# Dropping the special ramp-up block of a software pipeline and moving its score matmuls one slot ahead

**Profile.** How to read it: one execution, slowest core, us unless ns; L and a number is a source line. 1 busy time by engine, 2 the same in 40 slices (tenths; PEclk the granted TensorE clock), 3 DMA queues, 4 the chain that set the end, 5 groups by cost and what they waited for, 6 DMA issues and landing times.

```text
span 3074.3 us, 72493 instructions
## 1 busy us (share of the span) xinstructions
PE 2874.0 (93%) x28542; PEld 2210.5 (72%) x28542; DVE 1924.1 (63%) x6596; ACT 1202.0 (39%) x2713; POOL 482.3 (16%) x615
## 2 busy tenths in 40 slices
PE   8788988999999999999999999978999858999998
PEld 4677457777777777777777777645666638999998
DVE  4444467777777777777777777465677654444444
ACT  1222232333433333343333433234555514555554
POOL 0665000000000000000000000012333212333333
PEclk9889998999999999999999999999999968999999
DMA  3323500101101010010101001111222132222222
GB/s 137 115 86 101 213 23 5 33 22 33 36 22 33 23 33 29 26 36 23 33 22 33 31 27 33 34 37 40 67 74 61 47 107 46 36 38 39 35 39 32
DMA packets 91874, 148.90 MB, mean 48 GB/s; under 512 B 19168, under 2 KB 74464, under 8 KB 88320
## 3 DMA queue, kind: packets, MB, share of 16 engines
q1 hardware_dynamic: 70944, 106.91, 10.5%
q0 software_dynamic: 20448, 37.32, 5.7%
q10 hardware_dynamic: 144, 0.03, 0.0%
HBM read 95.93 MB, written 48.27 MB: 47 GB/s over the span
## 4 chain that ended last, share of the span: by engine, by line
PE 86%; DVE 7%; ACT 2%; issue 2%; DMA 1%; another core or an unknown queue 1%; SPq 0%; POOLq 0%; DVEq 0%; ACTq 0%
PE ps L997 15%; PE ps L816 14%; PE ps L2047 8%; PE ps L1062 8%; PE ps L2062 8%; PE ps L1031 4%; PE ps L978 4%; PE ps L417 3%; PE ps L263 2%; PE ps L428 2%; PE ps L264 2%; PE ps L846 2%; PE ps L847 2%; PE ps L275 2%; PE ps L1539 1%
## 5 line engine op out<-in xcount | busy, mean ns | idle before, releaser
L816 PEld LDWEIGHTS ps<-arena 128*128 128x128 f32 x4096 | 537.6, 193 | 30.1 <-ACT arena L824 3.3
L997 PE MATMUL ps<-arena 128*128 128x256 f32 x2048 | 550.4, 392 | 1.9 <-DVE arena L1007 1.0
L816 PE MATMUL ps<-arena 128*128 128x128 f32 x4096 | 540.6, 276 | 2.9 <-ACT arena L824 2.9
L997 PEld LDWEIGHTS ps<-arena 128*128 128x128 f32 x2048 | 354.8, 190 | 163.5 <-issue 133.3
L824 ACT ACTIVATE arena<-ps 128x256 f32<-128x256 f32 x512 | 196.0, 383 | 546.5 <-PE ps L816 546.1
L1062 PE MATMUL ps<-arena 128*16 128x256 f32 x4096 | 271.5, 383 | 10.5 <-DVE arena L1092 9.9
L1780 POOL MEMSET arena<- 128x3072 f32 x1 | 2.7, 2659 | 1702.6 <-PE ps L997 1702.6
L2047 PE MATMUL ps<-arena 128*128 128x128 f32 x2272 | 267.7, 276 | 0.7 <-DVE arena L2119 0.7
L2047 PEld LDWEIGHTS ps<-arena 128*128 128x128 f32 x2272 | 261.7, 193 | 1.2 <-DVE arena L2119 1.1
L2062 PE MATMUL ps<-arena 128*128 128x256 f32 x1136 | 256.8, 379 | 0.0
L1083 DVE SCALAR_TENSOR_TENSOR arena<-arena 128x128 f32<-128x128 f32 x256 | 73.8, 288 | 281.4 <-ACT arena L1074 281.3
(11 more groups left out here) (286 smaller groups left out, 4739.1 us busy)
## 6 DMA issues: line engine op xcount, KB each, us to landing
xw_scratch<-arena SPq DMA_DIRECT2D x32, 512.0 KB, 2.7
arena<-xw_scratch SPq DMA_DIRECT2D x256, 64.0 KB, 2.7
arena<-in_W SPq DMA_DIRECT2D x16, 1024.0 KB, 5.2
arena<-ys_scratch SPq DMA_DIRECT2D x16, 512.0 KB, 5.0
xn_scratch<-arena SPq DMA_DIRECT2D x32, 129.0 KB, 2.7
arena<-in_xT SPq DMA_DIRECT2D x8, 512.0 KB, 8.8
arena<-in_kinT SPq DMA_DIRECT2D x1, 4096.0 KB, 17.0
arena<-in_xtb SPq DMA_DIRECT2D x32, 128.0 KB, 2.3
```

The source lines that it names most:

```text
L816: m = e.matmul(bank(b)[:, 128 * i:128 * i + 128], kin[:, k, 2 * jp + i, :], xcT[:, k, 128 * blk:128 * blk + 128], start=(k == 0), stop=(k ...
L997: m = e.matmul(bank(7)[:, 0:256], G[blk % 2][:, j, :], kout[:, j, :], start=(j == 0), stop=(j == 31))
```

**Old kernel.**

- median of 3 runs: 3074.69 us (3073.22 to 3076.07)
- profiled execution: 3076.07 us, span 3074.3 us
- TensorE (PE) busy: 2874.0 us, 93%
- VectorE (DVE) busy: 1924.1 us, 63%
- ScalarE (ACT) busy: 1202.0 us, 39%
- mean granted TensorE clock: 0.972
- granted clock, 450 to 460 us / 460 to 470 us: 0.75 / 0.50
- TensorE busy in 450 to 460 us: 1.96 of 10 us
- TensorE busy in 600 to 620 us: 20.00 of 20 us

**Task.**

```python
# product-key memory (layer 0), on 4096 rows, 32 blocks of 128
xn = (x - mu) * rsqrt(var + eps) * gamma + beta
sim = einsum('pbnhd,hkpd->pbnhk', q(xn), keys)     # "sim": folded into one matmul by Kc
s, i = top_k(sim, 8)                               # twice 8 of 64, per head
scores, pk = top_k(s_x + s_y, 8)                   # 8 of the 64 sums
o = einsum(inputs, key_in[idx])                    # done densely: "gdense", all 4096 keys
o = gelu(o) * softmax(scores)                      # scattered in by one-hot matmuls: "wgroup"
out = einsum(o, key_out[idx])                      # dense: "outmm"
# recurrence (layer 1): 256 steps over the rows above
a = xw_t + h @ Wh; c = sig(f) * c + sig(i) * tanh(g); h = sig(o) * tanh(c)
```

**Change tried.** The block of code after iteration -2 is left out on TensorE and ScalarE. All 16 projections of block 1 are done in iteration -1 (before: the last 8 only). The transposes of block 0 go to slot 14 of iteration -2, and the scores of block 1 to its slots 14 and 15; ScalarE gets the exp of block 0 and the normalisation of block 1 at place 5. In all iterations the two halves of sim go one slot ahead: the first into the slot of the transposes, the second into the one after. VectorE's list and SyncE's are unchanged, and so is the amount of work.

```diff
--- before.py
+++ after.py
@@ -1102,7 +1102,7 @@
             return range(t, t + 1) if 0 <= t < 8 * NBLK else ()
 
         def turn_of(i):
-            return {-1: 10, 0: 8}.get(i, 6) if i > -2 else None
+            return {-2: 14, -1: 10, 0: 8}.get(i, 6)
 
         def norms_of(k):
             return range(max(0, 2 * k - 4), max(0, 2 * k - 2)) if k < 7 else range(k + 3, k + 4)
@@ -1119,7 +1119,7 @@
                             step_tensor(e, t)
                     if i >= 0:
                         outmm_tensor(e, i, jp)
-                    if more and (i != -1 or jp >= 8):
+                    if more:
                         gdense_tensor(e, i + 2, jp)
                     if i == -2 and jp == 6:
                         sim_tensor(e, 0, 0)
@@ -1134,16 +1134,10 @@
                         xw_tensor(e, i - 1, 1)
                     if more and jp == turn_of(i):
                         ztrans_tensor(e, i + 2)
-                    if i > -2 and next_ and jp == turn_of(i) + 1:
+                    if next_ and jp == turn_of(i):
                         sim_tensor(e, i + 3, 0)
-                    if i > -2 and next_ and jp == turn_of(i) + 2:
+                    if next_ and jp == turn_of(i) + 1:
                         sim_tensor(e, i + 3, 1)
-                if i == -2:
-                    sim_tensor(e, 1, 0)
-                    for jp in range(8):
-                        gdense_tensor(e, 1, jp)
-                    ztrans_tensor(e, 0)
-                    sim_tensor(e, 1, 1)
             for k in range(LAG):
                 for t in step_of(NBLK, k):
                     step_tensor(e, t)
@@ -1169,27 +1163,20 @@
                         seed_scalar(e, t)
                     for t in step_of(i, k):
                         cell_scalar(e, t)
-                    if more and (i != -1 or k >= 4):
+                    if more:
                         gdense_scalar(e, i + 2, 2 * k)
-                    if i > -2 and more and k == turn_of(i) // 2:
+                    if more and k == turn_of(i) // 2:
                         ztrans_scalar(e, i + 2)
-                    if more and (i != -1 or k >= 4):
+                    if more:
                         gdense_scalar(e, i + 2, 2 * k + 1)
                     if past and k == 0:
                         x1_scalar(e, i - 1)
                     if i == -2 and k == 2:
                         sim_norm_scalar(e, 0)
-                    if i > -2 and more and k == 1:
+                    if more and k == (5 if i == -2 else 1):
                         topk_scalar(e, i + 2)
-                    if i > -2 and next_ and k == 2:
+                    if next_ and k == (5 if i == -2 else 2):
                         sim_norm_scalar(e, i + 3)
-                if i == -2:
-                    sim_norm_scalar(e, 1)
-                    for jp in range(8):
-                        gdense_scalar(e, 1, jp)
-                        if jp == 1:
-                            topk_scalar(e, 0)
-                    ztrans_scalar(e, 0)
             for k in range(LAG):
                 for t in step_of(NBLK, k):
                     gates_scalar(e, t)
```

**After the run.** Change in run time: +0.82%.

The changed kernel takes 3100.58 us (median of 4 runs, 3100.16 to 3100.95) against 3075.38 us (median of 4 runs of the kernel before), a ratio of 1.0082 (95% interval 1.0064 to 1.0100), so it is 25 us slower. The profiled execution took 3098.36 us, span 3096.6 us, mean granted clock 0.974. TensorE has 28542 matmuls in both, and its busy time went from 2874.0 to 2880.9 us, so of the 22.3 us by which the span grew at most 6.9 us show as busy, and the rest is idle.

The account below looks back on a forecast made before the run. The prediction took TensorE, never idle, to bound the steady blocks and VectorE's top-k and one-hot chain the ramp. 3074.7 + 28 (steady waits) - 8 (ramp) = about 3094 us, range 3081 to 3102.

Parts of the forecast that it names:

- a covered wait laid bare: Steady blocks: the second sim pair, one slot earlier, reaches its bank at 650.50 us and waits until about 651.45.
- VectorE can't be earlier: Steady blocks: VectorE works almost without a gap from L1039, which starts on TensorE's xw result at 641.22 us.
- the wait would not wear off: Steady blocks: VectorE and TensorE are tied again in every block, so the wait recurs: 27 blocks x 1.05 = +28 us.
- The size of the wait: Before the second sim pair in each steady block: 0.95 us waiting plus some 0.1 refilling, 1.05 us in all.
- The size of the ramp's gain: Ramp, about 416 to 494 us: dropping the block after i = -2 and sooner transposes and sims give -8 us.
- the scores of block 1 follow the first transposes at once: Ramp: block 1's sims come right behind block 0's transposes, ending their top-8 some 6 us before 453.97.
- VectorE's second wait in the ramp: Ramp: one slot less before the sims of block 2 cuts 1 to 2 us more of the 4.46 us wait.
- The other side named, 3066 us: Steady blocks: early bank read or slack given back within the block leaves only the ramp's gain; faster by over 0.2%: 0.08.

**Why the prediction was right, and which of its terms were off.**

**The main cause.** The change is 25 us slower because TensorE, idle for no moment of a steady block before, now waits in 27 blocks for VectorE to finish reading the PSUM bank that the second half of the score matmuls, moved one slot ahead, overwrites. The wait shows as 0.9 us, and the block grew by 1.14 us, from 48.73 to 49.87 us: 30.8 us in all. Against that stands some 5.5 us gained in the ramp. With the shift of the score matmuls alone the kernel took 3103.95 us, with the ramp's change alone (the block after iteration -2 dropped, the steady slots as they were) 3069.66 us, and with the shift kept but VectorE's read of the bank done first it took 3067.51 us, all against 3075.63 us. In this last run the recurrence step, which the moved matmuls also hold up, still came 1.72 us later than before, and the block took 48.73 us, so that delay costs nothing by itself.

**The step that carried the prediction: a covered wait laid bare.** It said that the bank is released at a time that VectorE's own list sets, that TensorE reached the second half of the scores (L846) 2 us after that before, and would now reach it 0.95 us ahead once 2.85 us of other work stood behind it. That held. VectorE ended the read 10.1 us after it took up the xw result in both kernels, so of the two only TensorE's order moved. The Trainium skill, page "Perfetto Trace Analysis", section "Optimization Strategy", says to look for the gaps of the engine that matters and the semaphore behind each, and that the same gap coming back over a stretch can mean that SBUF or PSUM space ran out. The trace has such a gap (before L846, 27 times, each time behind L952, the last read of the bank). Here it came from the order of the two lists: an earlier read, of the same bank, removed it. A bank of its own was not tried. The prediction's sentence that VectorE can't be earlier holds for its list as it stood: with the read moved ahead in it, the bank was free 1.8 us after the transposes started, where it was 4.7 us.

**That the wait would not wear off.** The prediction argued that VectorE is tied to TensorE again in each block, through the xw result, for which it waits 1.66 us before and after. That held: the gap is there in all of the 27 blocks, and the block length is constant.

**The size of the wait, 1.05 us predicted, 1.14 us measured.** In the changed kernel TensorE was ready at 643.62 + 0.89 = 644.51 us (0.89 is the step from one projection to the next in the chain), and the matmul began at 645.59: 1.08 us. The profile shows 0.91 us of it as idle, as it counts the matmul before to 644.67. The rest is the refill: 0.93 us from the first to the second pair of matmuls, where it is 0.86 us in flow. The prediction let the matmul follow the read by 0.12 us; it followed by 0.15 us (645.44 to 645.59), and TensorE was ready a little sooner than worked out. Over 27 blocks the term was 28 us in place of 30.8.

**The size of the ramp's gain, 8 us predicted, 5.5 us measured** (with the ramp's change alone; interval 2.5 to 8.3; its trace shows 4.8 us up to the first output matmul, counted from the start of the stage). This is the term that was most off. The interval alone would still allow 8 us; the traces of the four kernels with the new ramp do not, as in them the first output matmul comes 4.1 to 5.4 us sooner. The prediction let the scores of block 1 follow the first transposes at once and put the end of their top-8 6 us sooner. Counted from the start of the stage, VectorE read the transposes 6.4 us sooner (27.5 us in place of 33.9), but the second half of the top-8 began only 4.7 us sooner (31.8 in place of 36.5). The 1.7 us between went on TensorE: before, the second half of the scores began 0.14 us after the read, now 1.93 us after it. The first half ran slowly, 1.58 us to its second pair in place of 0.86 (0.7 us), and a projection stands between the halves (0.9 us).

Behind the slow half is a wait that the prediction did not see. The exp of block 0 now stands in ScalarE's list ahead of gelus whose inputs were there, and holds them until the top-k is done:

```profile
435.70 0.26 ACT L929 ACTIVATE arena<-arena 128x64 f32<-128x64 f32 x1 [2.30 <-DVE arena L884]
```

TensorE stood idle for 5.01 us behind these gelus, and after that its clock was low. The granted clock was 0.81 between 430 and 440 us and 0.85 in the ten after, where it was 1.00 in both before:

```profile
430.00:440.00 10.00, 4.99 (x38) 4.80 (x38) 9.72 (x53) 5.33 (x10) 0.00 (x0) 0.81 0.00 1
440.00:450.00 10.00, 8.23 (x38) 5.41 (x37) 5.53 (x43) 2.19 (x6) 0.00 (x0) 0.85 0.01 2
```

(a stretch of the kernel after: its length, the busy time of TensorE's matmuls and weight loads, VectorE, ScalarE and GpSimd, then the granted clock, the DMA share and GB/s). The transposes took 0.90 us for 0.49, the projection ahead of them 2.08 for 1.05 and the first pair of score matmuls 1.74 for 1.02. VectorE waited for the transposes and the scores; the projection was over 0.34 us before the transposes could start. Over the whole of 430 to 490 us the granted clock is about the same in both kernels (0.82 before, 0.83 after); what changed is where the low stretch falls. The Trainium skill, page "TensorE: Matmul & The Clock Gate", section "What's actually happening", has the idle array at 1.2 GHz and the busy one at 2.4 GHz; the trace agrees, as such instructions took about twice as long. The prediction had also taken 1 to 2 us off VectorE's second wait in the ramp, that for the transposes of the next block; only 0.14 us of it went (4.46 to 4.32 us), and why is open. The split between order and clock is read from the trace and was not tried by a run.

**The sum.** The steady blocks cost 2.8 us more than forecast and the ramp gave some 2.5 us less, both to the same side, and the kernel before took 0.7 us more than the 3074.7 us that the sum starts from. So the time of 3100.58 us lies 6.6 us over the forecast of 3094 us and 1.4 us under the top of its range, 3102 us.

**The other side named, 3066 us.** The prediction's way to a faster kernel rested on VectorE's read coming early enough, or on the queue giving the time back within the block. Neither was so as the kernel stands. With the read moved forward in VectorE's list the time was 3067.51 us, so the first condition was the right one.

**What to carry to other kernels.**

On an engine that is never idle, moving an instruction ahead costs what its wait loses in cover: before a move, find when the resource that it needs is released, and compare this with the time at which it would now be reached. Releases that another engine makes on its own timetable don't move along. A loss of 1.14 us that comes back 27 times outweighs a one-time gain of 5.5 us in the fill; and where such a wait appears, the cheapest cure can be in the list of the engine that releases, here two short reads done 3 us sooner.

**What was not expected of the hardware.**

In the tail of the stage, where every step waits for the one before, the clock made 1.4 us of difference by itself. After a wait of about 2.5 us the same 16 matmuls of a recurrence step ran at either of the clock's two levels, 1.2 and 2.4 GHz, first in the kernel before, then after:

```profile
1991.01 1.91 PE L1062 MATMUL ps<-arena 128*16 128x256 f32 x16 [2.46 <-DVE arena L1092]
```

```profile
2014.68 1.06 PE L1062 MATMUL ps<-arena 128*16 128x256 f32 x16 [2.45 <-DVE arena L1092]
```

With the matmuls behind them this is 4.49 us to the next step in one (granted clock 0.66 between 1990.5 and 1995.5 us) and 3.05 us in the other (1.00 between 2014.5 and 2019.5 us), where the two kernels run the same lists. The same matmuls, after a wait of 2.45 to 2.54 us, took 1.48 us with the second half of the scores put back and 1.10 us with VectorE's read moved ahead. So in such a chain a microsecond or two between single executions says nothing of a change.
